# Splitting the first rank's load around the last pair's scatters in a fused attention and expert kernel

**Trace summary.** One profiled execution on the slowest core, in us unless ns is written; L12 is line 12 of the kernel. 1 busy time (PEld: TensorE's weight loads), 2 busy tenths in 40 slices (PEclk: granted clock), 3 DMA queues, 4 the chain that ended last, 5 costly groups with the idle time before them and its releaser, 6 DMA issues.

```text
span 158.1 us, 2828 instructions
## 1 busy us (share of the span) xinstructions
PE 131.0 (83%) x740; PEld 111.4 (70%) x740; DVE 112.9 (71%) x415; ACT 91.0 (58%) x267; POOL 85.3 (54%) x106
## 2 busy tenths in 40 slices
PE   0355899838995789978989999999999999993691
PEld 0332678617874577856969998999999999782580
DVE  1499999969999553447898789789855897522670
ACT  3633898876787524055748798888755884200011
POOL 8300006457877777730657777777776677770000
PEclk9999999965555555999999999999999999999879
DMA  4899999999999995669999999999856421377976
GB/s 124 222 407 423 417 418 408 389 374 364 381 377 376 379 373 178 164 214 287 351 355 374 296 364 302 356 316 375 280 190 193 125 88 53 101 305 260 325 263 217
DMA packets 32466, 46.50 MB, mean 294 GB/s; under 512 B 3049, under 2 KB 27317, under 8 KB 32188
## 3 DMA queue, kind: packets, MB, share of 16 engines
q1 hardware_dynamic: 27968, 37.15, 68.9%
q0 software_dynamic: 3888, 8.53, 14.7%
q10 hardware_dynamic: 588, 0.54, 1.0%
HBM read 27.95 MB, written 20.48 MB: 306 GB/s over the span
## 4 chain that ended last, share of the span: by engine, by line
PE 41%; DMA 21%; DVE 12%; SPq 9%; issue 7%; POOL 5%; ACT 2%; POOLq 0%; DVEq 0%
PE bank L1099 19%; DMA x_all<-in_x_dram 11%; PE bank L1116 11%; SPq L261 7%; PE bank L1082 6%; PE bank L1162 5%; POOL rows_in L374 5%; DMA w_all<-rows_out 3%; DMA rows_out<-w_all,pick_idx 2%; DMA xg<-rows_in 2%; DVE S L662 2%; DMA rows_in<-n_row,slot_all 2%; DVE ND L677 1%; DVE picked L747 1%; POOL rows_out L388 1%
## 5 line engine op out<-in xcount | busy, mean ns | idle before, releaser
L388 POOL DMA_INDIRECT rows_out<-w_all,pick_idx x49 | 48.5, 989 | 24.5 <-issue 10.2
L374 POOL DMA_INDIRECT rows_in<-n_row,slot_all x32 | 32.3, 1008 | 31.1 <-DVE slot_all L758 20.3
L1099 PE MATMUL bank<-xT,w_all 128*128 128x128 f32 (+2 forms) x256 | 40.1, 300 | 0.2
L1099 PEld LDWEIGHTS bank<-xT,w_all 128*128 128x128 f32 x256 | 35.6, 191 | 1.1 <-issue 0.8
L559 ACT ACTIVATE xT<-bank,nws 128x256 f32<-128x256 f32 x64 | 26.9, 471 | 11.9 <-PE bank L1082 11.8
L1116 PE MATMUL bank<-w_all,act_t 128*128 128x256 f32 x92 | 25.4, 382 | 0.8 <-DVE act_t L892 0.7
L892 DVE TENSOR_TENSOR act_t<-sg,bank 128x256 f32<-128x256 f32 x32 | 13.4, 419 | 11.9 <-ACT sg L563 11.4
L1116 PEld LDWEIGHTS bank<-w_all,act_t 128*128 128x128 f32 x92 | 15.6, 191 | 2.3 <-DVE act_t L892 1.5
L1082 PE MATMUL bank<-ident,xg 128*128 128x128 f32 x92 | 15.4, 274 | 1.3 <-DMA xg<-rows_in 1.3
L563 ACT ACTIVATE sg<-bank 128x256 f32<-128x256 f32 x32 | 12.2, 383 | 5.9 <-PE bank L1099 5.2
L1082 PEld LDWEIGHTS bank<-ident,xg 128*128 128x128 f32 x92 | 11.8, 141 | 5.2 <-DMA xg<-rows_in 2.1
(11 more groups left out here) (146 smaller groups left out, 231.0 us busy)
## 6 DMA issues: line engine op xcount, KB each, us to landing
w_all<-in_L_ffn_w_dram SPq DMA_DIRECT2D x12, 1024.0 KB, 9.9
rows_in<-w_all SPq DMA_DIRECT2D x8, 1056.0 KB, 14.7
xg<-rows_in SPq DMA_DIRECT2D x32, 264.0 KB, 5.3
w_all<-rows_out SPq DMA_DIRECT2D x2, 1024.0 KB, 5.3
w_all<-rows_out SPq DMA_DIRECT2D x2, 512.0 KB, 6.9
w_all<-rows_out SPq DMA_DIRECT2D x4, 256.0 KB, 8.0
rows_out<-w_all,pick_idx POOLq DMA_INDIRECT x49, 3.1
x_all<-in_x_dram SPq DMA_DIRECT2D x2, 256.0 KB, 10.4
```

Source lines behind the costliest of these rows:

```text
L374: pool.indirect_dma_start(rows_in, bass.IndirectOffsetOnAxis(ap=slot_all[:, b, k:k + 1], axis=0), n_row[:, b, :], None)\
L388: pool.indirect_dma_start(rows_out, bass.IndirectOffsetOnAxis(ap=pick_idx[:, e, a:a + 1], axis=0), yo[e][:, a, :], None, bounds_check=PICK ...
L1099: last = nc.tensor.matmul(FG[j][:, a, lo:lo + slots], w13_all[:, expert(e), h, a, :], xT[:, j, h, lo:lo + slots], start=(h == 0), stop=(h ...
```

**Old kernel.**

| | us |
|---|---|
| median of 3 runs | 158.72 (158.57 to 159.36) |
| the profiled execution | 159.84 |
| its span | 158.1 |
| TensorE products busy | 131.0 (83%) |
| VectorE busy | 112.9 (71%) |
| GpSimd busy | 85.3 (54%) |

**Computes.**

```python
x = x + wkv(time_decay, time_first, layernorm(x), ctx)           # (8, 128, 256) float32
h = rmsnorm(layernorm(x)) * norm_w
scores = softmax(h @ gate_w.T); topk_w, topk_ids = top_k(scores, 4)   # weights normed over the 4
routed[t] = sum over the 4 picks of  w * (silu(g) * u) @ w2[e],  g, u = split(h[t] @ w13[e])
shared = silu(h @ shared_gate_w) * (h @ shared_up_w) @ shared_down_w
x = x + layernorm(x) + routed + shared
```

**Change tried.** The first rank's load of 1 MB becomes two of 0.5 MB (tiles 0 to 3 and 4 to 7). The second is issued behind the wait for the last pair's scatters, ahead of the second rank's load. TensorE's products of the first rank split in the same way, and its four shared products stand between the two halves. VectorE waits for the halves at its tiles 0 and 2.

```diff
+        first_gathered = [sem(f"first_gathered{h}") for h in range(2)]
...
-            for r in range(K):
-                if r == 0:
-                    sp.wait_ge(row_out[0], 16 * EARLY_OUT)
-                    sp.wait_ge(s["fixed"], fixes)
-                if r == 1:
-                    sp.wait_ge(row_out[1], 48)
-                if r == K - 1:
-                    sp.wait_ge(row_out[2], 32)
-                rows = ranked[K - 1 - r].rearrange("(p b) c -> p b c", p=P)
...
+            sp.wait_ge(row_out[0], 16 * EARLY_OUT)
+            sp.wait_ge(s["fixed"], fixes)
+            sp.dma_start(G[0][:, 0:4, :], rank_of(0)[:, 0:4, :]).then_inc(first_gathered[0], 16)
+            sp.wait_ge(row_out[1], 48)
+            sp.dma_start(G[0][:, 4:8, :], rank_of(0)[:, 4:8, :]).then_inc(first_gathered[1], 16)
+            sp.dma_start(G[1], rank_of(1)).then_inc(gathered[1], 16)
+            for h in range(2):
+                sp.dma_start(G[2][:, 4 * h:4 * h + 4, :], rank_of(2)[:, 4 * h:4 * h + 4, :]).then_inc(third_gathered[h], 16)
+            sp.wait_ge(row_out[2], 32)
+            for c in range(SUMS_DVE):
+                sp.dma_start(G[3][:, 2 * c:2 * c + 2, :], rank_of(3)[:, 2 * c:2 * c + 2, :]).then_inc(last_gathered[c], 16)
...
+                    if r == 0 and b % 2 == 0:
+                        dve.wait_ge(first_gathered[b // 2], 16)
...
+            def rank_rows(r, q):
+                last = nc.tensor.matmul(FT[q], diag[:, q, r, :], G[r][:, 2 * q + 1, :], start=False, stop=(r == K - 1))
+                if r == K - 1:
+                    last.then_inc(s["tile_summed"], 1)
+
+            def shared_rows(q):
                 pe.wait_ge(s["sh_a"], 3 + q // 2)
                 nc.tensor.matmul(FT[q], act_s[:, q // 2, q % 2 * T:(q % 2 + 1) * T], sdn[:, :], start=False, stop=False)
...
+            pe.wait_ge(first_gathered[0], 16)
+            rank_rows(0, 0)
+            rank_rows(0, 1)
+            for q in range(B - SUMS_DVE):
+                shared_rows(q)
+            pe.wait_ge(first_gathered[1], 16)
+            rank_rows(0, 2)
+            rank_rows(0, 3)
+            pe.wait_ge(gathered[1], 16)
+            for q in range(B - SUMS_DVE):
+                rank_rows(1, q)
```

More of the change, by code:

```diff
@@ L306, in _, with rank_of @@
             ranked = rows_out.rearrange("(r n) c -> r n c", r=K)
-            for r in range(K):
-                if r == 0:
-                    sp.wait_ge(row_out[0], 16 * EARLY_OUT)
-                    sp.wait_ge(s["fixed"], fixes)
-                if r == 1:
-                    sp.wait_ge(row_out[1], 48)
-                if r == K - 1:
-                    sp.wait_ge(row_out[2], 32)
-                rows = ranked[K - 1 - r].rearrange("(p b) c -> p b c", p=P)
[L316 to L323, removed]
+            def rank_of(r):
+                return ranked[K - 1 - r].rearrange("(p b) c -> p b c", p=P)
+            sp.wait_ge(row_out[0], 16 * EARLY_OUT)
[9 more added lines that the diff above has]
+                sp.dma_start(G[3][:, 2 * c:2 * c + 2, :], rank_of(3)[:, 2 * c:2 * c + 2, :]).then_inc(last_gathered[c], 16)
             ov = out.rearrange("b t c -> t b c")
@@ L929, in _ @@
             for r in range(K):
-                if r < K - 2:
+                if r == 1:
                     dve.wait_ge(gathered[r], 16)
                 for b in range(SUMS_DVE):
+                    if r == 0 and b % 2 == 0:
+                        dve.wait_ge(first_gathered[b // 2], 16)
                     if r == K - 2 and b % 2 == 0:
@@ L1150, in _ @@
                 nc.tensor.matmul(FT[q], ident[:, :], base_all[:, SUMS_DVE + q, :], start=True, stop=False)
-            for q in range(B - SUMS_DVE):
+            def rank_rows(r, q):
[3 more added lines that the diff above has]
+            def shared_rows(q):
                 pe.wait_ge(s["sh_a"], 3 + q // 2)
                 nc.tensor.matmul(FT[q], act_s[:, q // 2, q % 2 * T:(q % 2 + 1) * T], sdn[:, :], start=False, stop=False)
[L1154 to L1165, removed]
+            pe.wait_ge(first_gathered[0], 16)
[9 more added lines that the diff above has]
+                rank_rows(1, q)
+            for q in range(B - SUMS_DVE):
+                if q % 2 == 0:
+                    pe.wait_ge(third_gathered[q // 2], 16)
+                rank_rows(2, q)
+            for q in range(B - SUMS_DVE):
+                pe.wait_ge(last_gathered[q], 16)
+                rank_rows(3, q)
 _INS = ['x', 'ctx_2048', 'L0_xattn_time_decay', 'L0_xattn_time_first', 'L0_ffn_norm_w', 'L0_ffn_gate_w',
```

**Effect.** Slower: a run takes 1.0% more time than it did.

The changed kernel takes 160.00 us (median of 22 runs, 158.45 to 161.98) against 158.67 us (22 runs, 157.08 to 160.74) for the kernel before. The ratio is 1.0101 (95% interval 1.0073 to 1.0129): slower by 1.0%, some 1.6 us. The changed kernel's profiled execution took 160.49 us, its span 158.8 us.

The account below looks back on a forecast made before the run. Behind the expert loop, memory and then TensorE were taken to bound the kernel. Moved load +1.5 us, scatter -0.8, TensorE -0.5 made about +0.2 us on 158.72 us: 158.9 us predicted, range 157.8 to 160.2.

Parts of the forecast that it names:

- The last pair's scatter gains about 0.8 us: Behind the expert loop: the last pair's scatter, 3.91 us before, should land about 0.8 us sooner with 0.5 MB less beside it.
- The 0.5 MB moved behind it cost about 1.5 us: Behind that scatter: 0.5 MB more at 354 GB/s costs 1.5 us; the last rank's pieces come about 0.7 us later.
- TensorE gives 0.5 us back: In TensorE's rank products: the second half's products split the wait; up to 1 us of clock loss returns, 0.5 us counted.
- its price: In the rank products: about 3.3 us at the 0.50 clock was said to cost TensorE about 1.6 us.
- behind the data by the clock alone: At the end of the rank products: TensorE's lag behind the data was put down to the 0.50 clock only.
- The shared products between the halves only trade places: In TensorE's wait: shared products swap with half of the first rank's and fill none of the old idle time.
- The worst case, 160.2 us: Behind the expert loop: the scatter gains nothing and the clock falls as late as before, giving 160.2 us.

**Why the prediction was wrong.**

The forecast was 158.9 us, no change that counts, in a range of 157.8 to 160.2 us. The change made the kernel slower by 1.0% (ratio 1.0101, 1.0073 to 1.0129), 160.00 us by the median. The time lies in the range, the direction was missed.

**The main cause is TensorE's clock.** The change turned one idle wait of 3.8 us behind the first rank's products into two, of 2.1 and 1.9 us, with 1.1 us of products between. In the kernel before, the granted clock went to 0.50 (1.2 GHz of 2.4) for 3.4 us, from 148.9 us on, when the sums were already running. In the changed kernel it fell in the second wait and stayed at 0.50 for 6.8 us. The twelve products of the last three ranks, 7.15 us before, took 8.24 us, and TensorE ended 3.1 us behind the last piece of data in place of 1.3 us. With four filler products, which nobody reads, in each of the two waits, and nothing else changed, the clock stayed at 1.00, the twelve products took 5.96 us, the last piece came when it had, and the kernel was level with the one before (ratio 1.0005, 0.9966 to 1.0044). Four such products in the first wait alone did the same (1.0012, 0.9964 to 1.0060), and in a variant with the shared products put back ahead of both waits the clock fell 0.2 us before the second wait began. So the first wait is the one shown to count; the second was never filled alone.

On the Trainium skill's page "TensorE: Matmul & The Clock Gate", the section "Loop structure matters more than you think" warns that a loop with a long wait for a DMA between its matmuls lets the array go cold, back to the slow clock. The trace agrees in kind, with waits of 2.1 and 1.9 us: 0.50 from 146.0 to 152.9 us.

Point by point:

- *The last pair's scatter gains about 0.8 us, because half of the load beside it is gone.* Right in kind and somewhat small: it landed after 2.74 us in place of 3.91 us, a gain of 1.17 us.
- *The 0.5 MB moved behind it cost about 1.5 us in a stretch where memory is saturated, so that the last pieces come 0.7 us later.* The balance was smaller: counted from the scatter, the last piece came at 15.44 us against 15.23 us, 0.2 us later. With 1.17 us gained that leaves about 1.4 us for the moved half, close to the 1.5 us.
- *TensorE gives 0.5 us back, since the products of the second half split its wait.* This is the step that failed. The granted clock of 0.50 had been read in the profile, its price had been worked out at 1.6 us, and the split was taken for a relief. It was the reverse: the low stretch came earlier, when waiting hid a little of it, but lasted twice as long. The lag of TensorE behind the last piece grew by 1.8 us (1.29 to 3.10 us) where 0.5 us less was forecast. With the 0.2 us of the data this is the 2.0 us by which the profiled tail grew. The price was too high as well, and TensorE wasn't behind the data by the clock alone, as the forecast had it: with the wait of the kernel before filled and the clock at 1.00, TensorE's end came 0.7 us sooner and was still 0.7 us behind the last piece.
- *The shared products between the halves only trade places with products that were ready anyway.* Right: with the shared products put back ahead of both halves and the loads as changed, the kernel stayed slow (1.0097, 1.0064 to 1.0129), with the same 6.8 us at 0.50.
- *The worst case, 160.2 us, was the scatter gaining nothing and the clock falling as late as before.* The time came near it by another way: the scatter gained more than forecast, and the clock fell earlier.

What stays open: the kernel before, with its own wait filled, ran at a ratio of 0.9966 (0.9925 to 1.0006), so some 0.4% may still lie between the two kernels with the clock out of it. The traces would put 0.25 us of that on the data (19.22 against 19.47 us from the last pair's scatter to the end); the intervals are too wide to say more. With the load in two halves and neither moved, the kernel was as slow as the changed one (159.94 us, 1.0098, 1.0061 to 1.0134), though in its one trace the clock stayed at 1.00 through a wait of 3.3 us and the sums. There the last pair's scatter landed 0.8 us later than before, and not 1.2 us sooner as in the changed kernel; how much of that loss was the clock's isn't settled. Each kernel's low stretch is known from one traced execution.

**What to carry to other kernels.**

When a change splits a wait of TensorE, read the granted clock behind that wait first: two shorter waits with little work between cost more here than one long one, though the idle time was about the same (4.1 against 3.8 us), and filling the first of them was enough. Compare when the last data land with when the engine ends; a growing lag at the same data is the engine's pace and not the loads. A few filler products in the wait are a cheap test for that, and here were worth the whole loss.

**What the runs showed of the hardware.**

- With four filler products (1.9 us) in the first of two waits the granted clock stayed at 1.00 through a second wait of 1.56 us and the sums behind it; without them it was at 0.50 for 6.8 us. Each is one trace.
- A scatter issued just ahead of large loads lands late. The last expert's second, issued at 139.47 us, held the last rank's loads until 145.77 us, 6.3 us; in the kernel before the same scatter was through within 2.7 us. In the changed kernel it cost nothing visible, since the ranks ahead kept memory at 381 to 421 GB/s from 143 to 147 us. With fillers in the first wait alone it held them 7.1 us, VectorE then waited 0.87 us for the last rank, and the last piece came at 15.89 us from the last pair's scatter in place of 15.44 us. The Trainium skill's page "DMA: Bandwidth & Descriptors", section "Queues, rings and completion order", says that each DMA engine takes turns between the queues that have work for it. The late landing fits that; no run here shows the turns themselves.
- Two loads of 0.5 MB issued together ahead of the last pair's scatters held the last of them up more than one load of 1 MB: it landed after 4.7 and 5.7 us in the two traces with halves, against 3.9 us in both with one load. With one half ahead of it and the other behind, it landed after some 2.7 us. Why two hold it up more wasn't tried.
